# Four row buffers normalised in place, instead of two loaded and two written, in the first normalisation of a GNN kernel

## The edit

All four buffers take part as input and output. Step s uses buffer s mod 4; ScalarE writes its result over its input, the store goes out of the same buffer, and the next load of that buffer waits for that store to have landed. Four loads are issued at the start, where it was two. The load of step s+4 is issued behind the store of step s+1. The small statistics tiles stay double (`two = b % 2`), and the order of `moments`, `scales` and the work between them on VectorE stays as it was.

```diff
-        row_in = [X[:, :, :, :].rearrange("p q c k -> p q (c k)"), XR[:, :, :]]
-        row_out = [G[:, :, :], OUT[:, :, :]]
+        rows_in_place = [X[:, :, :, :].rearrange("p q c k -> p q (c k)"), XR[:, :, :], G[:, :, :], OUT[:, :, :]]
...
-            for b in range(2):
+            for b in range(ROWS):
                 load_rows(b, QUAD * P * b)
...
-            with sp.Fori(0, NQ // 2 - 2) as i:
-                for b in range(2):
-                    s = 2 * i + b
-                    store_rows(s, b, QUAD * P * s)
-                    load_rows(b, QUAD * P * (s + 2))
-            for s in range(NQ - 4, NQ - 2):
-                store_rows(s, s % 2, QUAD * P * s)
-                load_rows(s % 2, QUAD * P * (s + 2) if s + 2 < NQ - 1 else N - QUAD * P)
-            store_rows(NQ - 2, 0, QUAD * P * (NQ - 2))
-
-            sp.wait_ge(a_stored[0], 16 * (NQ // 2))
-            store_rows(NQ - 1, 1, N - QUAD * P)
+            store_rows(0, 0, 0)
+
+            def store_and_load(g):
+
+                for b in range(ROWS):
+                    s = ROWS * g + b + 1
+                    store_rows(s, (b + 1) % ROWS, QUAD * P * s)
+                    wait_alone(sp, a_stored[b], 16 * g + 16)
+                    load_rows(b, QUAD * P * (s + ROWS - 1) if not isinstance(g, int) or b < ROWS - 1 else N - QUAD * P)
+
+            with sp.Fori(0, GROUPS - 2) as g:
+                store_and_load(g)
+            store_and_load(GROUPS - 2)
+            for s in range(NQ - ROWS + 1, NQ - 1):
+                store_rows(s, s % ROWS, QUAD * P * s)
+
+            sp.wait_ge(a_stored[(NQ - 2) % ROWS], 16 * GROUPS)
+            store_rows(NQ - 1, ROWS - 1, N - QUAD * P)
...
-            def normalise(i, b, free):
+            def normalise(g, b):
...
-                if free:
-
-                    act.wait_ge(a_stored[b], 16 * i)
                 for j in range(QUAD):
-                    nc.scalar.activation(row_out[b][:, j, :], row_in[b][:, j, :], ACT.Relu, bias=ms[:, b, 2, j:j + 1],
-                                         scale=ms[:, b, 1, j:j + 1]).then_inc(a_out, 1)
+                    nc.scalar.activation(rows_in_place[b][:, j, :], rows_in_place[b][:, j, :], ACT.Relu,
+                                         bias=ms[:, two, 2, j:j + 1], scale=ms[:, two, 1, j:j + 1]).then_inc(a_out, 1)
...
-            with dve.Fori(0, NQ // 2 - A_MID - 2) as i:
-                for b in range(2):
-                    moments(A_MID + i, b)
-                    perm_step(2 + 4 * i + 2 * b, 0)
-                    scales(A_MID + i, b)
-                    perm_step(3 + 4 * i + 2 * b, 1)
...
+            with dve.Fori(2, GROUPS - 1) as g:
+                for b in range(ROWS):
+                    moments(g, b)
+                    perm_step(2 * ROWS * (g - 2) + 2 + 2 * b, 0)
+                    scales(g, b)
+                    perm_step(2 * ROWS * (g - 2) + 3 + 2 * b, 1)
```

More of the change, by code:

```diff
@@ L64, in build_gnn @@
         A_MID = A_COUNT + 2
+        ROWS = 4
+        GROUPS = NQ // ROWS
+        assert NQ % ROWS == 0 and 2 * A_COUNT == ROWS and 2 * A_MID == 2 * ROWS
         STEPS = EC // (2 * A_COUNT * CB)
@@ L254, in build_gnn @@
         quads_ready = sem("quads_ready")
-        a_loaded = [sem(f"a_loaded{b}") for b in range(2)]
+        a_loaded = [sem(f"a_loaded{b}") for b in range(ROWS)]
         a_stats = sem("a_stats")
@@ L260, in build_gnn @@
         a_out = sem("a_out")
-        a_stored = [sem(f"a_stored{b}") for b in range(2)]
+        a_stored = [sem(f"a_stored{b}") for b in range(ROWS)]
         x_staged = sem("x_staged")
@@ L427, in load_rows @@
             def load_rows(b, row):
-                sp.dma_start(row_in[b], x[ds(row, QUAD * P), :].rearrange("(p c) d -> p c d", c=QUAD)).then_inc(a_loaded[b], 16)
+                sp.dma_start(rows_in_place[b], x[ds(row, QUAD * P), :].rearrange("(p c) d -> p c d", c=QUAD)).then_inc(a_loaded[b], 16)
             def store_rows(s, b, row):
                 wait_alone(sp, a_out, QUAD * (s + 1))
-                sp.dma_start(H[0][ds(row, QUAD * P), :].rearrange("(p c) d -> p c d", c=QUAD), row_out[b]).then_inc(a_stored[b], 16)
+                sp.dma_start(H[0][ds(row, QUAD * P), :].rearrange("(p c) d -> p c d", c=QUAD), rows_in_place[b]).then_inc(a_stored[b], 16)
             sp.wait_ge(pads_set, 2)
@@ L623, in _ @@
                 pool.wait_ge(edges_loaded, 64)
-                for b in range(2):
-                    pool.wait_ge(a_stored[b], 16 * (NQ // 2))
+                for b in range(ROWS):
+                    pool.wait_ge(a_stored[b], 16 * GROUPS)
                 for k in range(4):
@@ L1258, in _ @@
             last.then_inc(next_built, 1)
-            def normalise(i, b, free):
-                s = 2 * i + b
+            def normalise(g, b):
+                s, two = ROWS * g + b, b % 2
                 act.wait_ge(a_stats, s + 1)
-                nc.scalar.activation(ms[:, b, 0, :], mv[:, b, :, 1], ACT.Sqrt, bias=eps[:, 0:1]).then_inc(a_std, 1)
+                nc.scalar.activation(ms[:, two, 0, :], mv[:, two, :, 1], ACT.Sqrt, bias=eps[:, 0:1]).then_inc(a_std, 1)
                 act.wait_ge(a_norm, s + 1)
-                if free:
-                    act.wait_ge(a_stored[b], 16 * i)
                 for j in range(QUAD):
-                    nc.scalar.activation(row_out[b][:, j, :], row_in[b][:, j, :], ACT.Relu, bias=ms[:, b, 2, j:j + 1],
-                                         scale=ms[:, b, 1, j:j + 1]).then_inc(a_out, 1)
[L1274 to L1278, removed]
+                    nc.scalar.activation(rows_in_place[b][:, j, :], rows_in_place[b][:, j, :], ACT.Relu,
+                                         bias=ms[:, two, 2, j:j + 1], scale=ms[:, two, 1, j:j + 1]).then_inc(a_out, 1)
+            for g in range(2):
+                for b in range(ROWS):
+                    normalise(g, b)
             split_weights()
-            with act.Fori(A_MID, NQ // 2) as i:
-                for b in range(2):
-                    normalise(i, b, True)
+            with act.Fori(2, GROUPS) as g:
+                for b in range(ROWS):
+                    normalise(g, b)
             act.wait_ge(quads_ready, 1)
@@ L1473, in count_step, with moments, scales @@
                                 ALU.mult).then_inc(cnt_built, 1)
-            def moments(i, b):
-                s = 2 * i + b
-                if not isinstance(i, int) or i > 0:
+            def moments(g, b):
+                s, two = ROWS * g + b, b % 2
+                if not isinstance(g, int) or s > 1:
                     dve.wait_ge(a_out, QUAD * (s - 1))
-                dve.wait_ge(a_loaded[b], 16 * i + 16)
+                dve.wait_ge(a_loaded[b], 16 * g + 16)
                 for j in range(QUAD):
-                    v.bn_stats(mvb[:, b, j, :], row_in[b][:, j, :]).then_inc(a_link, 1)
+                    v.bn_stats(mvb[:, two, j, :], rows_in_place[b][:, j, :]).then_inc(a_link, 1)
                 wait_alone(dve, a_link, (QUAD + 1) * s + QUAD)
                 for j in range(QUAD):
-                    last = v.bn_aggr(mv[:, b, j, :], mvb[:, b, j, :])
+                    last = v.bn_aggr(mv[:, two, j, :], mvb[:, two, j, :])
                 last.then_inc(a_stats, 1)
-            def scales(i, b):
-                s = 2 * i + b
+            def scales(g, b):
+                s, two = ROWS * g + b, b % 2
                 dve.wait_ge(a_std, s + 1)
-                v.reciprocal(ms[:, b, 1, :], ms[:, b, 0, :]).then_inc(a_link, 1)
+                v.reciprocal(ms[:, two, 1, :], ms[:, two, 0, :]).then_inc(a_link, 1)
                 dve.wait_ge(a_link, (QUAD + 1) * s + QUAD + 1)
-                v.scalar_tensor_tensor(ms[:, b, 2, :], mv[:, b, :, 0], -1.0, ms[:, b, 1, :], ALU.mult,
+                v.scalar_tensor_tensor(ms[:, two, 2, :], mv[:, two, :, 0], -1.0, ms[:, two, 1, :], ALU.mult,
                                        ALU.mult).then_inc(a_norm, 1)
             def counts(i):
-                for b in range(2):
-                    moments(i, b)
-                    for k in range(STEPS * (2 * i + b), STEPS * (2 * i + b + 1)):
+                for b in (2 * i, 2 * i + 1):
+                    moments(0, b)
+                    for k in range(STEPS * b, STEPS * (b + 1)):
                         count_step(k, k % 2)
                         if k % STEPS == 0:
-                            scales(i, b)
+                            scales(0, b)
             counts(0)
@@ L1522, in _ @@
                 nd[:, k, :] for k in range(16))
-            moments(A_COUNT, 0)
+            moments(1, 0)
             dve.wait_ge(cnt_done, 1)
@@ L1526, in _ @@
             link(v.tensor_copy(cntf, banks[2][:, 0:NT]))
-            scales(A_COUNT, 0)
+            scales(1, 0)
             v.tensor_tensor(ns, cntf, loops, ALU.subtract)
@@ L1540, in _ @@
             v.tensor_tensor_scan(fcum, ones[:, 0:NT], cntf, 0.0, ALU.mult, ALU.add).then_inc(nodes_counted, 1)
-            moments(A_COUNT, 1)
+            moments(1, 1)
```

(29 more changed lines are left out.)

## The program it belongs to

```python
def _layernorm(x, axis=-1, eps=1e-05):
    m = jnp.mean(x, axis=axis, keepdims=True)
    v = jnp.var(x, axis=axis, keepdims=True)
    return (x - m) / jnp.sqrt(v + eps)

h = jnp.maximum(_layernorm(x, axis=-1), 0.0)                  # the stage that changes
x = x + L0_gnn(h, edge_index, ...)   # 3 layers: segment mean of x[src], two products, norm, relu, residual
h = jnp.maximum(_layernorm(x, axis=-1), 0.0)
x = x + L1_gnn(h, ...)               # 3 layers: segment mean, two products, relu but in the last
```

## Baseline

| | before |
|---|---|
| time, median of 3 | 2482.89 us |
| profiled execution: its own time | 2482.01 us |
| profiled execution: span | 2480.3 us |
| busy share PE / DVE / ACT / POOL | 91% / 66% / 48% / 38% |
| chain that ended last, by engine | PE 66%, DVE 12%, issue 8%, DMA 5%, ACT 5% |
| last store of the row stage issued | 208.44 us |
| first matmul of layer 0 begins | 220.07 us |

### Its profile

The page is one execution under the profiler, slowest core; times in us unless marked ns, Lnnn a source line. Parts: engine busy times, 40 slices in busy tenths (PEclk is TensorE's granted clock), DMA queues, the critical chain, the costliest instruction groups (busy, mean ns, idle before and its releaser), DMA issues.

```text
span 2480.3 us, 48340 instructions
## 1 busy us (share of the span) xinstructions
PE 2247.6 (91%) x10954; PEld 1825.5 (74%) x10955; DVE 1643.3 (66%) x3191; ACT 1187.7 (48%) x2555; POOL 943.8 (38%) x1081
## 2 busy tenths in 40 slices
PE   2245999998999998988999899999999999999998
PEld 1244777787887887656888788888788888877786
DVE  8875997777998777978777544444444445665454
ACT  2344565455665555989777533333333334112222
POOL 0573745554553221675644400211401110563333
PEclk9956999999999999999999999999999999999999
DMA  7475664453855443999888854544745453896553
GB/s 251 171 272 175 191 187 132 123 155 107 230 157 153 125 148 104 261 287 277 211 204 228 211 178 162 151 125 139 217 161 161 123 147 124 266 295 191 165 164 106
DMA packets 211643, 448.59 MB, mean 181 GB/s; under 512 B 29359, under 2 KB 32231, under 8 KB 206450
## 3 DMA queue, kind: packets, MB, share of 16 engines
q1 hardware_dynamic: 152674, 308.18, 36.7%
q0 software_dynamic: 58896, 139.64, 25.2%
HBM read 279.54 MB, written 168.66 MB: 181 GB/s over the span
## 4 chain that ended last, share of the span: by engine, by line
PE 66%; DVE 12%; issue 8%; DMA 5%; ACT 5%; POOL 1%; SPq 1%; DVEq 1%; POOLq 0%; ACTq 0%
PE bank L1162 19%; PE bank L1164 19%; PE bank L1163 19%; PE bank L1128 6%; PE bank L1154 3%; DVE work L1842 2%; DMA X<-h 2%; DVE work L1847 2%; DVE work L1885 1%; DMA X<-in_x 1%; DVE xlo L1829 1%; DVE mvb L1481 1%; ACT work L1342 1%; ACT work L1331 1%; DMA XR<-in_x 1%
## 5 line engine op out<-in xcount | busy, mean ns | idle before, releaser
L1300 ACT CAST xhi<-bank 128x512 fp32r<-128x512 f32 x474 | 278.1, 587 | 656.3 <-PE bank L1128 646.2
L1885 DVE TENSOR_TENSOR work<-bank,bias 128x512 f32<-128x512 f32 x474 | 327.0, 690 | 373.8 <-PE bank L1164 366.3
L740 POOL DMA_INDIRECT G<-h,stage_i x192 | 209.4, 1091 | 682.2 <-DVE V L1944 614.6
L1829 DVE TENSOR_TENSOR xlo<-bank,xhi 128x512 fp32r<-128x512 f32 x474 | 325.5, 687 | 173.7 <-ACT xhi L1300 173.3
L1162 PE MATMUL bank<-W,xhi 128*128 128x512 f32 x948 | 400.5, 422 | 11.8 <-DVE xlo L1829 11.6
L1164 PE MATMUL bank<-W,xlo 128*128 128x512 f32 x948 | 379.3, 400 | 0.0
L1163 PE MATMUL bank<-W,xhi 128*128 128x512 f32 x948 | 378.8, 400 | 0.0
L1128 PE MATMUL bank<-ident,X 128*128 128x128 f32 x1896 | 288.0, 275 | 38.0 <-DMA X<-h 15.9
L1128 PEld LDWEIGHTS bank<-ident,X 128*128 128x128 f32 x1896 | 233.2, 141 | 117.0 <-issue 43.7
L1372 ACT CAST vhi<-bank 128x512 fp32r<-128x512 f32 x186 | 109.2, 587 | 406.6 <-PE bank L1154 406.6
L1162 PE MATMUL bank<-wspare,xhi 128*128 128x512 f32 x632 | 262.8, 416 | 6.9 <-DVE xlo L1829 6.9
(11 more groups left out here) (296 smaller groups left out, 4581.7 us busy)
## 6 DMA issues: line engine op xcount, KB each, us to landing
h<-OUT SPq DMA_DIRECT2D x395, 256.0 KB, 3.5
X<-h SPq DMA_DIRECT2D x395, 256.0 KB, 3.0
x<-Y SPq DMA_DIRECT2D x79, 256.0 KB, 5.6
XR<-x SPq DMA_DIRECT2D x79, 256.0 KB, 2.8
X<-in_x SPq DMA_DIRECT2D x10, 1024.0 KB
XR<-in_x SPq DMA_DIRECT2D x10, 1024.0 KB, 7.2
h<-G SPq DMA_DIRECT2D x10, 1024.0 KB, 4.9
h<-OUT SPq DMA_DIRECT2D x10, 1024.0 KB, 4.9
```

Source lines behind the costliest of these rows:

```text
L740: pool.indirect_dma_start(out=G[:, j, :], out_offset=None, in_=H[l], in_offset=bass.IndirectOffsetOnAxis(ap=stage_i[:, j:j + 1], axis=0)). ...
L1300: nc.scalar.copy(xhi[:, b, :, :].rearrange("p c k -> p (c k)"), psT[b][:, :]).then_inc(xhi_ready, count(q, j))
L1829: v.tensor_tensor(xlo[:, b, :, :].rearrange("p c k -> p (c k)"), psT[b][:, :], xhi[:, b, :, :].bitcast(F32).rearrange("p c k -> p (c k)"), ...
L1885: v.tensor_tensor(HB[:, b, :], psH[b][:, :], bias[:, l, :], ALU.add).then_inc(hb_ready, count(q, j))
```

## Forecast, written ahead of the run

The row stage was taken as bound by VectorE's tables and weights up to about 118 us, then also by waits for loads. 2482.9 less 11 us gave 2472 us, between 2465 and 2478 us 8 times in 10.

## Timing with the edit

Run time went down by 0.67%.

The changed kernel takes 2466.28 us, the median of 3 runs (2465.65 to 2466.68), against 2482.89 us. The ratio is 0.9933, 95% interval 0.9919 to 0.9946: 16.6 us less. The profiled execution itself took 2466.68 us, its span is 2464.9 us. TensorE's first matmul of layer 0 begins at 206.94 us, where it was 220.07: 13.1 us of the gain lie ahead of layer 0. The first product with weights shifts by the same amount, from 222.63 to 209.53 us.

What follows compares the result with a forecast made beforehand.

Steps and rivals of the forecast that it cites:

- VectorE's own pace of 6.2 us a step: Row steps 8 to 19: with load waits gone, VectorE needs about 6.2 us a step, about 75 us instead of 87.
- a DMA floor of 6.3 us: Row steps 8 to 19: 2.1 MB a step at 332 GB/s takes 6.3 us, nearly the same floor as VectorE's.
- four steps loaded when step 8 begins: Row stage at 118 us: four steps are loaded, and each load is issued some 12 us before it is needed.
- GpSimd's chain: Ahead of layer 0: table gathers from 80.32 us, table stored at 202.4, only then the first tile gathers; this chain stays.
- This term of the sum: Ahead of layer 0: GpSimd's 11.46 us wait before its first tile gathers vanishes, so layer 0 begins about 11 us earlier.
- GpSimd's gathers may start 1 or 2 us sooner: Start of the row stage: steps 2 and 3 arrive early, which may start GpSimd's gathers 1 or 2 us sooner.
- The other side: Row stage: saturated DMA makes stores take 12 us and delays loads, about 2487 us; slower by over 0.2% had chance 0.04.

## Review

### Why the prediction was right, and where its sizes were off

The forecast was 2472 us, between 2465 and 2478, and faster: the kernel took 2466.28 us, 16.6 us less where 11 were forecast. Direction and mechanism held; the size was two thirds of the measured one. That the shift of layer 0 came as near as 11 to 13.1 us is partly luck: five differences of 1.2 to 3.5 us, all named below, went both ways.

The main cause: loads are issued earlier, all of the first four at the start, and from then on each behind the store three steps back and not two. With all four buffers in place, but loads issued only as early as in the kernel before, the kernel took 2482.85 us (ratio 0.9997), so that alone carries the gain. VectorE no longer waits about 3.2 us in every second step; of the four waits of 2.1 to 4.1 us in the last four steps, two of 1.9 and 2.0 us remain. Steps 8 to 19 take 67.2 us instead of 86.8, and layer 0 begins at 206.94 us instead of 220.07.

Point by point:

- The forecast said that VectorE's own pace of 6.2 us a step and a DMA floor of 6.3 us set steps 8 to 19, 75 us for them. VectorE was right, at 6.03 us, for the eight steps that have permutation work between them. The last four have none, and they took 18.8 us, not 25: one started after 3.66 us, the others at the pace of DMA. That pace was taken too slow: 332 GB/s from the busiest window of before, which also held weights, vectors and zero rows, where 370 GB/s came in the window that loads and stores of row steps filled, 5.7 us a step. The last store was issued at 185.4 us; I had it landing near 198.
- The forecast had four steps loaded when step 8 begins, and each load issued 12 us before it is needed. Three were loaded, the fourth load was issued at 123.73 us; and the load of step 12 was issued at 129.84 us and needed at 139.35, 9.5 us later. With 6.9 us as the median from issue to landing that was still enough.
- The forecast said that GpSimd's chain would stay and cap the gain. It does: 8 more table gathers in the changed kernel, 10 us of them, moved layer 0 by 10.3 us and the time to 2480.08 us; with 40 fewer, which leaves out half of the table, layer 0 began 7.4 us earlier and the kernel took 2460.58 us. So the row steps, whose last store goes out at 185.4 us while GpSimd stores its table only at 200.2 us, would gain nothing more here by being faster still.
- The forecast said that the wait of 11.46 us before GpSimd's first tile gather vanishes. This term of the sum, its only one, was mis-sized: 2.67 us of the wait remain although the row stores have long landed, so it was worth 8.8 us.
- The forecast said that GpSimd's gathers may start 1 or 2 us sooner, and left that out of the sum. They start 3.5 us sooner, the whole wait of VectorE before step 2 (3.3 us) and a little more: that load had been issued at 30.51 us, behind weights and vectors, and landed at 40.9 us. With only two steps loaded at the start layer 0 began 3.7 us later than with four, at 210.62 us. The share of idle time in the window of 20 to 40 us (2.8 us of 20) had most of it; the rest of the wait lay behind 40 us.
- Not seen: the table gathers take 3.1 us longer from first to last. The gathers that grew are those that start beside VectorE's two-input operations, which now come closer together; that this is the reason is argued from the rows, not shown by a run.
- Not seen: the wait for the last table gather to land is 1.2 us shorter.
- Not seen either: in the kernel before it was not the tile gather but VectorE that let TensorE begin, 2.7 us later than the gather would have by the distance in the kernel after. I took the shift of one branch for the shift of the start; 10.4 us of the gather and 2.75 us of VectorE make the 13.1.
- The forecast took everything behind the stage as shifted one for one. In the two measurements the gain was 16.6 and 16.2 us, 3 us more than the shift. The layers' stretch scatters by 8 us over eight profiles of the two kernels and their variants, which run the same layers, and where these 3 us lie, or whether they are real, is not settled.
- The other side, that saturated DMA delays stores and with them the loads, did not come: the median store of 1 MB took 4.8 to 4.9 us to land, as before, and the slowest 9.9 us.

### What to carry to other kernels

When a wait for loads recurs, ask first when the load is issued. With two input buffers it goes out only when the step two earlier is done; giving the output buffers to the rotation lets it out a step of 6 us earlier at no cost in memory. That was more than the wait of 3 us, and it is this that pays, not the writing in place. Before counting such a gain, follow every branch that meets at the end of the stage. The branch that ends last now gives the start that you measure from; the one that ends last once it is shortened sets the cap; and a wait does not fall to nothing when its cause is gone, so what is left of it has to be subtracted. The 80 small indirect gathers in a row are such a cap here, and the next thing to shorten.

### What the runs showed of the hardware

GpSimd's indirect gathers took longer where they start beside operations of VectorE with two inputs in SBUF. In the kernel after, GpSimd's timeline in the permutation stage reads:

```profile
126.35 1.43 POOL L601 DMA_INDIRECT wspare_full<-next_tab,first_i  x1 [0.30 <-issue]
128.09 0.94 POOL L601 DMA_INDIRECT wspare_full<-next_tab,first_i  x1 [0.30 <-issue]
129.34 0.95 POOL L601 DMA_INDIRECT wspare_full<-next_tab,first_i  x1 [0.31 <-issue]
130.59 1.49 POOL L601 DMA_INDIRECT wspare_full<-next_tab,first_i  x1 [0.30 <-issue]
```

and VectorE's beside it:

```profile
126.28 0.69 DVE L1675 TENSOR_TENSOR wspare_full<-iota,qt_f 128x512 f32<-128x512 f32 x1
126.88 0.48 DVE L1677 TENSOR_TENSOR wspare_full<-wspare_full,nid 128x320 f32<-128x320 f32 x1
127.28 2.47 DVE L1484 BATCH_NORM_STATS2 mvb<-G 128x6 f32<-128x512 f32 x4
...
130.57 0.68 DVE L1675 TENSOR_TENSOR wspare_full<-iota,qt_f 128x512 f32<-128x512 f32 x1
```

The gathers of 1.43 and 1.49 us begin while VectorE is in a row of TENSOR_TENSOR, those of 0.94 and 0.95 us begin in its BATCH_NORM_STATS2, which has one input. Of the table gathers that start after 114 us, 56 in each profile, 18 in the kernel after begin inside such a TENSOR_TENSOR and take 0.97 to 1.89 us; the other 38 take 0.94 to 1.03 us. In the kernel before it is 16, of 0.94 to 1.90 us, and the other 40 take at most 0.95. Over 1.3 us take 11, 8, 10 and 11 of the 56 in the four profiles with the deep rotation and all table gathers, with a sum of 59.8 to 60.1 us over the 56; without the deep rotation it is 3, 6 and 6, with a sum of 56.9 to 57.4. No run took the VectorE operations away, so this is read from rows that lie beside each other and not shown by an experiment.

The other way round it costs VectorE: with eight gathers more in the kernel before, its TENSOR_TENSOR of 0.48 us took 1.00 and 1.80 us beside GpSimd's table operations. The Trainium skill, in "SBUF — State Buffer", section "Who interferes with whom", states that a VectorE instruction with two SBUF inputs contends with a GpSimd instruction that reads SBUF, and that the two then block each other instead of sharing. Both sets of rows agree that the two hold each other up. That one waits for the whole of the other fits the 1.80 us alone; VectorE's two operations ahead of it, at 208.02 and 208.43 us, took 0.48 and 0.68 us as elsewhere, although GpSimd's TENSOR_SCALAR ran until 208.86. The same section infers that a tensor_tensor does not hold up GpSimd's writing of descriptors. The gathers above grew by about 0.5 us, but they also read their offsets from SBUF, and no run tells which of the two was held up.

Loads and stores together moved 370 GB/s on this core at a DMA share of 1.00, where the fullest window of 20 us in the kernel before gave 332 at 0.97.
